# A mixture-of-experts layer on one core: gathers two experts ahead of the scatters in place of three

**Profiler page.** The page is one execution under the profiler, slowest core; times in us unless marked ns, Lnnn a source line. Parts: engine busy times, 40 slices in busy tenths (PEclk is TensorE's granted clock), DMA queues, the critical chain, the costliest instruction groups (busy, mean ns, idle before and its releaser), DMA issues.

```text
span 456.0 us, 7352 instructions
## 1 busy us (share of the span) xinstructions
PE 320.8 (70%) x2614; PEld 236.6 (52%) x2614; DVE 276.5 (61%) x955; ACT 161.1 (35%) x315; POOL 234.1 (51%) x220
## 2 busy tenths in 40 slices
PE   4361377999999887778868767788756756658610
PEld 3311343677877763455537656675545544546510
DVE  4369994898888588968786987767531222221010
ACT  4032106855655458512224322333322222223300
POOL 3260001865555240000037888878888788888752
PEclk9966556999999997999898888799997889897865
DMA  7705798310000040356222333333333333333321
GB/s 242 255 1 120 241 256 230 85 25 3 1 1 2 1 124 1 103 140 167 60 57 43 49 50 41 45 47 51 41 46 48 51 37 47 47 51 44 42 22 17
DMA packets 39522, 33.48 MB, mean 73 GB/s; under 512 B 7521, under 2 KB 34455, under 8 KB 39231
## 3 DMA queue, kind: packets, MB, share of 16 engines
q1 hardware_dynamic: 26879, 21.46, 17.5%
q0 software_dynamic: 12608, 11.56, 16.0%
HBM read 21.04 MB, written 11.97 MB: 72 GB/s over the span
## 4 chain that ended last, share of the span: by engine, by line
PE 34%; DVE 26%; POOL 12%; DMA 11%; issue 8%; ACT 5%; SPq 3%; POOLq 0%; DVEq 0%; ACTq 0%
POOL out_dram L622 8%; DVE arB L1448 6%; DMA arC<-rows,rowi 5%; PE ps L967 5%; PE ps L977 4%; PE ps L729 4%; PE ps L740 4%; POOL arC L608 4%; PE ps L677 3%; PE ps L730 3%; SPq L529 3%; DVE oh L1203 2%; DVE mx L1296 2%; PE ps L779 2%; PE ps L796 2%
## 5 line engine op out<-in xcount | busy, mean ns | idle before, releaser
L622 POOL DMA_INDIRECT out_dram<-arC,toki x64 | 103.6, 1619 | 28.6 <-issue 14.8
L1563 DVE TENSOR_SCALAR arC<-ps,arC 128x128 f32<-128x128 f32 x64 | 19.5, 346 | 94.6 <-PE ps L977 94.6
L608 POOL DMA_INDIRECT arC<-rows,rowi x64 | 64.2, 1003 | 23.5 <-issue 18.9
L967 PE MATMUL ps<-arC,arA 128*128 128x256 f32 (+1 forms) x192 | 64.7, 476 | 15.5 <-ACT arC L1158 15.5
L1166 ACT ACTIVATE arC<-ps,bup 128x256 f32<-128x256 f32 (+1 forms) x96 | 42.9, 472 | 47.0 <-PE ps L967 46.8
L977 PEld LDWEIGHTS ps<-arA,arC 128*128 128x128 f32 (+1 forms) x384 | 56.7, 221 | 5.2 <-issue 2.5
L977 PE MATMUL ps<-arA,arC 128*128 128x128 f32 (+1 forms) x384 | 55.7, 302 | 0.8 <-DVE arC L1563 0.8
L967 PEld LDWEIGHTS ps<-arC,arA 128*128 128x128 f32 (+1 forms) x192 | 36.9, 211 | 29.6 <-ACT arC L1158 23.2
L1158 ACT ACTIVATE arC<-ps 128x256 f32<-128x256 f32 x32 | 12.3, 383 | 86.7 <-PE ps L954 84.0
L1448 DVE SCALAR_TENSOR_TENSOR arB<-arB,cand 128x288 bf16<-128x288 f32 x84 | 39.2, 517 | 1.0
L954 PE MATMUL ps<-cf,arC 128*128 128x128 f32 x64 | 14.3, 307 | 32.8 <-DMA arC<-rows,rowi 32.8
(11 more groups left out here) (253 smaller groups left out, 677.5 us busy)
## 6 DMA issues: line engine op xcount, KB each, us to landing
out_dram<-arC SPq DMA_DIRECT2D x16, 256.0 KB, 2.6
arC<-keys POOLq DMA_DIRECT2D x2, 1024.0 KB, 5.8
arA<-in_w_up SPq DMA_DIRECT2D x1, 1364.0 KB
arA<-in_w_down SPq DMA_DIRECT2D x1, 1360.0 KB
arA<-factors SPq DMA_DIRECT2D x6, 216.0 KB
rows<-arB SPq DMA_DIRECT2D x1, 1024.0 KB
arC<-rows,rowi POOLq DMA_INDIRECT x64, 2.6
out_dram<-arC,toki POOLq DMA_INDIRECT x64
```

Source lines behind the costliest of these rows:

```text
L608: pool.indirect_dma_start(xg[:, e % 4, h, :], None, table, bass.IndirectOffsetOnAxis(ap=rowi[:, 2 * e + h:2 * e + h + 1], axis=0))\
L622: pool.indirect_dma_start(out, bass.IndirectOffsetOnAxis(ap=toki[:, 2 * n + h:2 * n + h + 1], axis=0), eo[:, n % 4, h, :], None, compute_o ...
L967: mm(ps[0:n, 1 + k, 0:CAP], wup[:, e // GS, k * P:k * P + n], xgT[:, e % 2, :], start=True, stop=True).then_inc(up_ready, 1)
```

**Timings so far.**

| | before |
|---|---|
| time, median of 3 | 460.81 us |
| profiled execution, its own time | 457.83 us |
| span of its trace | 456.0 us |
| granted TensorE clock, mean | 0.864 |
| busy: TensorE, VectorE, GpSimd | 70%, 61%, 51% |
| gathers L608 | 64, mean 1,003 ns, first at 234.7, last at 427.5 us |
| scatters L622 | 64, mean 1,619 ns, first at 246.4, last at 448.7 us |
| first weighting L1563 ends, first scatter starts | 245.37, 246.36 us |

**Reference program.**

```python
h = xf @ W_router + b_router
Sm = softmax(h, axis=-1)
G_ek, idx_ek = top_k(Sm.T, k)                  # E = 32 experts, k = 256 tokens each
tokens = xf[idx_ek]                            # gather
up = einsum('gjkh,ghf->gjkf', tok_g, W_up) + b_up      # 4 experts share one W_up
act = silu(up)                                 # 341 wide
Eout = einsum('ekf,efh->ekh', act, W_down) + b_down
weighted = G_ek[..., None] * Eout
y = zeros((bs, H)).at[idx_ek.reshape(-1)].add(weighted.reshape(-1, H))   # scatter-add
```

**Patch.** The loop of GpSimd that issues both kinds of transfer starts at -2, and in step n it issues the gathers of expert n+2 and then the scatters of expert n. Buffers and waits are as before.

```diff
-            for n in range(-3, E):
-                e = n + 3
+            for n in range(-2, E):
+                e = n + 2
                 if e < E:
                     pool.wait_ge(slots_listed, e // 2 + 1)
                     if e >= 4:
```

**Predicted.** GpSimd's issue of indirect transfers, 6.4 us per expert, was taken to bound the kernel from 246 us on. The closed loop added about +7 us in the search and +7 us later, together +14 us: 475 us, range 465 to 484 us.

**Outcome.** Run time went up by 6.1%.

The kernel takes 489.43 us (median of 6 runs, 487.66 to 491.54) against 461.05 us before (460.57 to 461.78) in the same session: ratio 1.0613, 95% interval 1.0585 to 1.0640, so slower by 28 us. The profiled execution took 489.64 us, its span is 487.8 us. No work was added: GpSimd's busy time is 234.2 us after and 234.1 us before.

A forecast was written before the change was run, and what follows sets the result against it.

The forecast's parts named there:

- a closed round over two experts: GpSimd's scatters of expert n release the gathers of n+3, whose turning must precede the result of n+2.
- GpSimd bounds this part at 6.4 us an expert.: From 246 us on: two scatters of 1.6 us, two gathers of about 1.0 us, 0.3 us between each.
- From the end of a weighting to the turning of the gather behind its scatters, 8.7 us.: Loop's first part: 1.0 us to the scatter, 3.5 scatters, 0.3 and 1.3 to the second gather, 2.6 landing.
- From turning to weighting, 4.5 us fast and 5.9 us slow, with a mix of both.: Loop's second part, late experts, by TensorE's speed: the loop needs 6.6 us fast or 7.3 us slow per expert.
- The sum: Search experts +7 us, some 22 later ones at +0.1 to +0.8 us about +7 us; together +14 us.
- The slow case of the prediction: Late experts with TensorE slow: 5.9 us from turning to weighting's end, loop 7.3 us per expert.
- Eight experts of the search at +0.9 us, +7 us.: Threshold search: the loop needs about 7.6 us per expert against 6.4 to 6.6 us before the change.
- the 6.5 us of the estimate: Search stage, turning to the weighting's end: 7.4 us before the change, expected to shrink to 6.5 us as waiting shrinks.
- At the end nearly nothing.: End of the kernel, after the last experts: nearly nothing was expected to change.
- The strongest way to the other side, that results come early enough to stay hidden.: Shorter lead hidden behind GpSimd's 6.4 us, search chain absorbs the shift: time stays 461 us; chance within 0.2% 0.05.

**Why the direction was right and the size was half.**

The prediction was 475 us, with a range of 465 to 484 us; the kernel took 489.43 us against 461.05 us. Slower was right, and the size was not: 28 us in place of 14.

The main cause of the loss is a closed round over two experts, and it was named. GpSimd issues a gather behind the scatters of an earlier expert; TensorE turns the gathered rows ahead of the down product that GpSimd's next scatters but one need. With the gathers three ahead this was hidden; with two it takes 14 to 17 us, more than GpSimd's own 12.8 us for two experts. It is shown by runs that changed one thing each. With the order of TensorE alone changed from expert 14 on, so that the down product comes ahead of the turning, the late experts returned from 100.4 to 90.3 us (before: 90.8) and the kernel took 474.3 us. With a lead of one, where the round falls on each expert, it took 709.4 us, 14.5 us an expert. With that order at every expert, a lead of two took 467.9 us and a lead of three 465.7 us (467.3 us over all ten of its runs), which leaves little of the 28 us. What the order costs by itself is contained in both, so for the first 14 experts these two times show that the loss hangs on the order, and not stage by stage how much of it the round took.

*GpSimd bounds this part at 6.4 us an expert.* Right: before, and with the order changed from 14 on, the experts follow at 6.45 to 6.5 us.

*From the end of a weighting to the turning of the gather behind its scatters, 8.7 us.* Slightly too long: from a scatter's start to the turning it is 7.7 us, and about 0.3 us more from the weighting (429.08 to 429.36 us in the trace after), 8.0 us, since the 1.0 us taken from a weighting's end to the scatter came from the first scatter alone. The Trainium skill, "DMA: Bandwidth & Descriptors", section "Anatomy of one DMA — SWDGE (gpsimd) path", puts a transfer issued from GpSimd at about 2.0 us plus its bytes at 436 GB/s; for 128 rows of 640 bytes that would be an estimate of 2.2 us. Where this trace has 2.6 us from the gather's start to its landing, before and after alike, the measurement decides, and the transfers did not become slower.

*From turning to weighting, 4.5 us fast and 5.9 us slow, with a mix of both.* This is the term that was mis-sized, the most for the experts after the search. The sum had 22 of them at +0.1 to +0.8 us, +7 us in all; measured are +9.0 us for six experts, 8 to 13, and +9.5 us for fourteen, 14 to 27. Two things were missed. First, the clock is not drawn from a mix: the turning that closes the round is the one ahead of which TensorE has waited longest, so it is the slow case that counted each time: among the late experts of the changed kernel, in seven rounds of seven. In one of them TensorE waited 4.7 us, its up products took 2.93 us in place of 1.56, and turning to weighting took 6.6 us; the mean of the seven is 6.3 us. With the 8.0 us ahead of it that is 14.3 us for two experts. The slow case of the prediction, 8.7 + 5.9 = 14.6 us, comes near that only because its first part was 0.7 us too long and its second 0.4 us too short; the sum did not take the slow case but a mix. Second, for experts 8 to 13 the price was taken from the late experts, while the ranks of the second half on TensorE and their scan on VectorE stand inside the round: 8.7 us from turning to weighting, 16.7 us for two experts, where the granted clock also fell from 1.00 to 0.82. Beside a late round with up products as slow, 6.6 us, that is 2.1 us more, an estimate of what the ranks and the scan take in this one round; for the stretch as a whole the clock's part and the ranks' were not separated.

The clock's part is shown for the late experts. With TensorE's waits filled with matmuls from expert 14 on, the granted clock rose to 0.95, those fourteen experts took 95.0 us in place of 100.4 and the kernel 478.8 us; the same matmuls in the kernel before changed nothing (461.6 us). And with the order changed the clock was 0.78 at no loss. So for these experts the clock did not cost time by itself: it lengthened the round, and only there was it paid. The Trainium skill, "TensorE: Matmul & The Clock Gate", section "Part 1: The HAM clock gate", says that "the default state is throttled, and activity releases the throttle"; by that rule more waiting brings more slow products, and the rows of the two kernels agree: TensorE's idle time before turnings was 32.8 us before and 59.9 us after, the mean up product 476 and 544 ns. The sum of those waits alone does not give the clock, though: over the late experts the changed kernel waited 29.6 us before turnings at a clock of 0.80, and with the order changed 11.0 us at 0.78.

*Eight experts of the search at +0.9 us, +7 us.* Somewhat too small: +9.4 us, 15.5 us for two experts against the 15.2 us that were forecast. It came as near as that by two errors against each other: over the four rounds of the search it was 8.4 us in the mean up to the turning and not 8.7, and from turning to weighting 6.6 to 7.6 us, 7.2 in the mean, and not the 6.5 us of the estimate. So little of the waiting behind the turning shrank, and the chain of the search did not absorb the shift.

*At the end nearly nothing.* Missed: +3.5 us. The last turning, of expert 31, still stands ahead of the down product of expert 30, and the scatters of expert 30 waited 5.37 us. With the order changed from 14 on the end took 27.6 us against 27.1 us before.

*The strongest way to the other side, that results come early enough to stay hidden.* In the rounds where TensorE ran fast this was so: in the run with its waits filled, scatters at 408.64 us did not wait, behind a turning to weighting of 4.5 us. In the changed kernel no round was like that: from expert 2 to 30 the scatters of every second expert came 7.3 to 10.3 us behind those before them, and not 6.4.

**What to carry to other kernels.**

Before shortening the lead of a prefetch, write down the round that it closes, in the order in which each engine does its work: transfer, landing, every step that stands ahead of the awaited result in that order, and the issue behind it. Divide by the lead and compare with the busiest engine's own pace; a lead that is long enough only when TensorE runs fast was too short here, since the products behind the longest waits were the slow ones. If the buffer must be given up, look first at the order: with the down product ahead of the turning, a lead of two cost about 7 us in all against 28 us, and about 5 us of that the order cost with a lead of three as well.

**What the runs showed of the hardware.**

- In the closed round the matmuls behind the wait ran at the slow level each time: among the late experts TensorE waited 2.0 to 4.7 us for the gather, and its up products then took 2.8 to 2.9 us in place of 1.56 us, which put off the scatters and so the next gather. With a lead of one the granted clock was 0.722 over the span and the mean up product 655 ns.
- Keeping TensorE busy in its waits raised the granted clock in the late stretch from 0.80 to 0.95 and still left single rounds at the slow level: in one of them the up products took 2.93 us and the scatters waited 1.59 us.
- The landing of an indirect gather stayed at 2.6 us whether GpSimd issued transfers almost without a break or waited between them.
